# An attention stage written out, its sums dealt in two halves, its maxima finished in five operations

### Which function is being tuned?

```python
q = _fq_sym(q, axis=-1)          # rounded to 127 levels, each token and head with its own scale
k = _fq_sym(k, axis=-1)
v = _fq_sym(v, axis=2)
attn = jnp.einsum('bhqd,bhkd->bhqk', q, k)
attn = jax.nn.softmax(attn.astype(jnp.float32), axis=-1)
attn = _fq_unsigned(attn, axis=-1)   # rounded to 255 levels of each row's maximum
out = jnp.einsum('bhqk,bhkd->bhqd', attn, v)
```

### Which lines change?

The loops of the attention stage are written out: every octet is emitted with plain numbers, so the waits are on constants, addresses are constants, and the semaphore increments (`passed`) that stood behind the waits in the loops are gone. In a step the sums are made in two halves of 256 columns: the products and the first half follow the first pair of blocks of scores and maxima, the second half follows the second pair. Before, products and sums followed all four. The wait for the copied products of the unit before stands with the first product of a unit. The maxima are finished in five operations in place of eight: the parts are kept in float32, and the upper 16 bits of each, read as bfloat16, are subtracted from it to give the next; the transposition reads the upper halves.

```diff
+def high(x):
+    return x.bitcast(BF16)[:, 1::2]
...
-        m_part = sb("m_part", [P, SPLITS, QB], BF16)
+        m_part = sb("m_part", [P, SPLITS, QB], F32)
...
-            with eng.Fori(0, H - 1) as h:
-                for c in range(NC_):
-                    u = h * NC_ + c
-                    octet(u, NOCT - 2, u + 1, NOCT - 1, c)
-                    octet(u, NOCT - 1, u + 2, 0, c)
-                    for o in range(NOCT - 2):
-                        octet(u + 1, o, u + 2, o + 1, 1 - c)
+            for u in range(UNITS):
+                for o in range(NOCT):
+                    w, ow = divmod(u * NOCT + o + NOCT + 1, NOCT)
+                    octet(u, o, *((w, ow) if w < UNITS else (None, None)))
...
+            def weigh(s, u, o, j):
+                first, last = o == 0 and j == 0, False
+                if first and u > 0:
+                    pe.wait_ge(pv_copied, u)
                 pe.wait_ge(rounded, s + 1)
...
+            def add_up(o, j, half):
+                cols = slice(half * 256, half * 256 + 256)
                 for n in range(SUB):
-                    mm = pe.matmul(ps_o[32 * n:32 * n + VT, :], ones_z[:, :], y[:, j % YS, n * 512:(n + 1) * 512], start=False, stop=last)
-                mm.then_inc(z_done, 1)
+                    mm = pe.matmul(ps_o[32 * n:32 * n + VT, cols], ones_z[:, :], y[:, j % YS, n * 512 + half * 256:n * 512 + half * 256 + 256], start=False, stop=(o == NOCT - 1 and j == OCT - 1 and half == 1))
+                if half == 1:
+                    mm.then_inc(z_done, 1)
...
-                    for n in range(SUB):
-                        if u is not None:
-                            scores(u, o, j, n, c)
-                        if w is not None:
-                            if ow == 0 and 4 * j + n == 4 * TURN_AT + 2 and not is_int(w, 0):
-                                pe.wait_ge(m_copied, w)
-                                pe.sem_inc(passed[0], 1)
-                            maxima(w, ow, 4 * j + n)
-                    if u is not None:
-                        s = (u * NOCT + o) * OCT + j - LAG
-                        if j >= LAG:
-                            weigh(s, u, o, j - LAG, o == 0 and j == LAG, False)
-                            continue
...
+                    for half in range(2):
+                        for n in (2 * half, 2 * half + 1):
+                            if u is not None:
+                                scores(u, o, j, n)
+                            if w is not None:
+                                if ow == 0 and w > 0 and 4 * j + n == 4 * TURN_AT + 2:
+                                    pe.wait_ge(m_copied, w)
+                                maxima(w, ow, 4 * j + n)
+                        if s is not None and s >= 0:
+                            us, os_, js = lagging(s)
+                            if half == 0:
+                                weigh(s, us, os_, js)
+                            add_up(os_, js, half)
...
-                vec.tensor_scalar(nm[:, :], m[:, :], -1.0, LOG, ALU.mult, ALU.add).then_inc(m_step, 1)
+                vec.tensor_scalar(m_part[:, 0, :], m[:, :], -1.0, LOG, ALU.mult, ALU.add).then_inc(m_step, 1)
...
-                for s in range(SPLITS):
-                    vec.wait_ge(m_step, k0 + 3 + 2 * s)
-                    vec.tensor_copy(m_part[:, s, :], nm[:, :]).then_inc(m_step, 1)
+                for s in range(1, SPLITS):
+                    vec.wait_ge(m_step, k0 + 2 + s)
+                    vec.tensor_tensor(m_part[:, s, :], m_part[:, s - 1, :], high(m_part[:, s - 1, :]), ALU.subtract).then_inc(m_step, 1)
                     yield
-                    if s < SPLITS - 1:
-                        vec.wait_ge(m_step, k0 + 4 + 2 * s)
-                        vec.tensor_tensor(nm[:, :], nm[:, :], m_part[:, s, :], ALU.subtract).then_inc(m_step, 1)
-                        yield
```

More of the change, by code:

```diff
@@ L528, in attention @@
         normed, o_out = sem("normed"), sem("o_out")
-        passed = [sem(f"passed{n}") for n in range(4)]
         block = ctx.enter_context(nc.Block())
-        M_STEPS = 8
+        M_STEPS = 5
         QA_DMAS, KE_DMAS = SPLITS, 2 * SPLITS
@@ L535, in attention, with over @@
         INVERT_OCT, NORM_OCT = 2, 4
-        def over(eng, octet):
+        def over(octet):
             for ow in range(NOCT):
-                octet(None, None, 0, ow, None)
-            octet(None, None, 1, 0, None)
-            for o in range(NOCT - 2):
-                octet(0, o, 1, o + 1, 0)
-            with eng.Fori(0, H - 1) as h:
-                for c in range(NC_):
-                    u = h * NC_ + c
-                    octet(u, NOCT - 2, u + 1, NOCT - 1, c)
-                    octet(u, NOCT - 1, u + 2, 0, c)
-                    for o in range(NOCT - 2):
-                        octet(u + 1, o, u + 2, o + 1, 1 - c)
[L553 to L559, removed]
+                octet(None, None, 0, ow)
+            octet(None, None, 1, 0)
+            for u in range(UNITS):
+                for o in range(NOCT):
+                    w, ow = divmod(u * NOCT + o + NOCT + 1, NOCT)
+                    octet(u, o, *((w, ow) if w < UNITS else (None, None)))
         def bank(ow, b):
@@ L574, in _, with scores @@
         def _(pe):
-            def scores(u, o, j, n, c):
+            def scores(u, o, j, n):
                 s = (u * NOCT + o) * OCT + j
@@ L579, in scores @@
                     pe.wait_ge(exp_done, 2 * s + n // 2 + 1)
-                    pe.sem_inc(passed[0], 1)
                 mm = pe.matmul(ps_s[:, n // 2, n % 2 * 512:(n % 2 + 1) * 512], ke[o % 2][E0:E0 + EROWS, j * P:(j + 1) * P],
-                               qe[E0:E0 + EROWS, c, n * 512:(n + 1) * 512], start=True, stop=True)
+                               qe[E0:E0 + EROWS, u % NC_, n * 512:(n + 1) * 512], start=True, stop=True)
                 if n % 2 == 1:
@@ L596, in turn_maxima @@
                 pe.wait_ge(m_step, (w + 1) * M_STEPS)
-                pe.sem_inc(passed[0], 1)
                 if more:
                     pe.wait_ge(a_reduced, (w + 1) * (NOCT * BLOCKS) + 4 * TURN_AT - BANKS + 1 + BANKS)
-                    pe.sem_inc(passed[0], 1)
-                pe.transpose(ps_a[0][:, :].bitcast(BF16)[0:SPLITS * QB, 0:P], m_part[:, :, :].rearrange("p s b -> p (s b)"), ident_b[:, :]).then_inc(m_turned, 1)
-            def weigh(s, u, o, j, first, last):
+                pe.transpose(ps_a[0][:, :].bitcast(BF16)[0:SPLITS * QB, 0:P], high(m_part[:, :, :].rearrange("p s b -> p (s b)")), ident_b[:, :]).then_inc(m_turned, 1)
+            def weigh(s, u, o, j):
+                first, last = o == 0 and j == 0, False
+                if first and u > 0:
+                    pe.wait_ge(pv_copied, u)
                 pe.wait_ge(rounded, s + 1)
@@ L613, in weigh, with lagging, octet @@
                         pe.matmul(ps_o[32 * n:32 * n + VT, :], v_tile[o % 2][:, GRP * VT:(GRP + 1) * VT], minus_half[:, :], start=False, stop=False)
+            def add_up(o, j, half):
+                cols = slice(half * 256, half * 256 + 256)
                 for n in range(SUB):
-                    mm = pe.matmul(ps_o[32 * n:32 * n + VT, :], ones_z[:, :], y[:, j % YS, n * 512:(n + 1) * 512], start=False, stop=last)
-                mm.then_inc(z_done, 1)
-            def octet(u, o, w, ow, c):
+                    mm = pe.matmul(ps_o[32 * n:32 * n + VT, cols], ones_z[:, :], y[:, j % YS, n * 512 + half * 256:n * 512 + half * 256 + 256], start=False, stop=(o == NOCT - 1 and j == OCT - 1 and half == 1))
+                if half == 1:
+                    mm.then_inc(z_done, 1)
+            def lagging(s):
+                u, rest = divmod(s, KT)
+                return u, *divmod(rest, OCT)
+            def octet(u, o, w, ow):
                 if w is not None:
-                    if ow == 0 and not is_int(w, 1):
+                    if ow == 0 and w % NC_ == 0:
                         pe.wait_ge(kr_in, w // NC_ * 16 + 16)
-                        pe.sem_inc(passed[0], 1)
                     pe.wait_ge(qa_in[ow % 2], (w * (NOCT // 2) + ow // 2 + 1) * (QA_DMAS * 16))
-                    pe.sem_inc(passed[0], 1)
                 if u is not None:
@@ L627, in octet @@
                         pe.wait_ge(qe_in, u * 16 + 16)
-                        pe.sem_inc(passed[0], 1)
                         pe.wait_ge(m_in, (u + 1) * (SPLITS * 16))
-                        pe.sem_inc(passed[0], 1)
                     pe.wait_ge(ke_in[o % 2], (u * (NOCT // 2) + o // 2 + 1) * (KE_DMAS * 16))
-                    pe.sem_inc(passed[0], 1)
                 for j in range(OCT):
                     if j == TURN_AT:
-                        if w is not None and ow == 0 and not is_int(w, 0):
+                        if ow == 0 and w > 0:
@@ L636, in octet @@
                             turn_maxima(w - 1, True)
-                        if w is None and is_int(u, UNITS - 2):
+                        if u == UNITS - 2 and o == NOCT - 1:
```

(95 more changed lines are left out.)

25 lines of the change are left out of this document (6 added, 19 removed).

### What did one profiled run look like?

How to read it: one execution, slowest core, us unless ns; L and a number is a source line. 1 busy time by engine, 2 the same in 40 slices (tenths; PEclk the granted TensorE clock), 3 DMA queues, 4 the chain that set the end, 5 groups by cost and what they waited for, 6 DMA issues and landing times. The chain is left out here.

```text
span 8379.4 us, 165554 instructions
## 1 busy us (share of the span) xinstructions
PE 6973.5 (83%) x45636; PEld 2174.8 (26%) x45636; DVE 6101.4 (73%) x10204; ACT 5070.4 (61%) x5082; POOL 3995.6 (48%) x2258
## 2 busy tenths in 40 slices
PE   6783999889898988989898988889898995666666
PEld 4330222222222222222222222222222222333333
DVE  4338988888888888888888888888888822433333
ACT  3440377777777777767777777777777782233222
POOL 0110266666666666666666666666666670000000
PEclk7775699999999999999999999999999996777676
DMA  1221000000000000000000000000000001000000
GB/s 54 60 62 22 6 11 16 12 16 12 16 12 16 18 12 17 12 16 12 16 12 17 16 13 16 12 16 12 16 16 13 12 11 39 8 15 8 8 8 5
DMA packets 462708, 144.02 MB, mean 17 GB/s; under 512 B 349783, under 2 KB 437979, under 8 KB 460924
## 3 DMA queue, kind: packets, MB, share of 16 engines
q1 hardware_dynamic: 461820, 132.97, 7.6%
HBM read 88.11 MB, written 35.26 MB: 15 GB/s over the span
## 5 line engine op out<-in xcount | busy, mean ns | idle before, releaser
L792 DVE TENSOR_REDUCE mx<-ps_a 128x1 f32<-128x512 f32 x8192 | 5094.8, 683 | 756.1 <-PE ps_a L591 755.5
L692 ACT ACTIVATE y<-ps_s,sk_u 128x1024 f32<-128x1024 f32 x4096 | 4343.2, 1111 | 1568.6 <-PE ps_s L581 1566.9
L728 POOL TENSOR_SCALAR p_int<-y 128x2048 f16<-128x2048 f32 x2048 | 3890.1, 1899 | 2211.8 <-ACT y L692 2209.0
L591 PE MATMUL ps_a<-kr,qa 48*128 (+1 forms) x8192 | 2664.5, 389 | 590.2 <-DVE mx L792 463.2
L581 PE MATMUL ps_s<-qe,ke 57*128 57x512 bf16 x8192 | 2216.5, 383 | 95.7 <-issue 45.2
L615 PE MATMUL ps_o<-y,ones_z 128*32 128x512 f32 x16384 | 2150.8, 602 | 0.0
L581 PEld LDWEIGHTS ps_s<-qe,ke 57*128 57x128 bf16 x8192 | 610.9, 94 | 2136.0 <-issue 1883.2
L591 PEld LDWEIGHTS ps_a<-kr,qa 48*128 48x128 bf16 x8192 | 641.2, 94 | 1851.1 <-issue 1696.0
L610 PE MATMUL ps_o<-p_int,v_tile 128*32 128x512 f16 x8192 | 826.0, 393 | 1.1 <-POOL p_int L728 1.1
L615 PEld LDWEIGHTS ps_o<-y,ones_z 128*32 128x32 f32 x16384 | 503.1, 110 | 220.9 <-issue 11.2
L610 PEld LDWEIGHTS ps_o<-p_int,v_tile 128*32 128x32 f16 x8192 | 210.1, 93 | 510.9 <-issue 506.7
(11 more groups left out here) (250 smaller groups left out, 3300.4 us busy)
## 6 DMA issues: line engine op xcount, KB each, us to landing
ke<-k_code_T SPq DMA_DIRECT2D x768, 32.0 KB
k_real_T<-k_real_s SPq DMA_DIRECT2D x32, 384.0 KB, 2.8
kr<-k_real_T SPq DMA_DIRECT2D x16, 768.0 KB, 7.7
qa<-q_code_T SPq DMA_DIRECT2D x768, 8.0 KB, 1.6
ke<-k_inv_T SPq DMA_DIRECT2D x768, 6.0 KB
v_tile<-v_int SPq DMA_DIRECT2D x256, 36.0 KB, 2.4
k_x<-ctx SPq DMA_DIRECT2D x32, 256.0 KB, 2.8
q_real_T<-q_real_s SPq DMA_DIRECT2D x16, 384.0 KB, 2.8
```

The lines of the kernel that those rows point to most:

```text
L591: pe.matmul(ps_a[bank(ow, b)][:, :], qa[ow % 2][:, t * P:(t + 1) * P], kr[:, w // NC_ % 2, kb * 512:(kb + 1) * 512], start=True, stop=True ...
L692: act.activation(y[:, j % YS, half * (QC // 2):(half + 1) * (QC // 2)], ps_s[:, half, :], ACT.Exp, scale=sk_u[:, c, o * OCT + j:o * OCT + ...
L728: pool.tensor_scalar(p_int[:, j % YS, :], y[:, j % YS, :], HALF, 1.0, ALU.add, ALU.mult).then_inc(rounded, 1)
L792: vec.tensor_reduce(mx[:, ow * QA + t, kb:kb + 1], ps_a[bank(ow, b)][:, :], AX.X, ALU.max).then_inc(a_reduced, 1)
```

### What were the times without the change?

| | us |
|---|---|
| median of 3 runs | 8386.75 (8385.15 to 8387.36) |
| the profiled execution, its span | 8381.16, 8379.4 |
| PE busy | 6973.5 (83%) |
| DVE busy | 6101.4 (73%) |
| ACT busy | 5070.4 (61%) |
| POOL busy | 3995.6 (48%) |
| maxima, line 792, x8192: busy, idle before | 5094.8, 756.1 (755.5 until PE) |
| exponentials, line 692, x4096: busy, idle before | 4343.2, 1568.6 |
| granted TensorE clock, 3000 to 5000 us | 0.98 of full speed |

### What did the forecast say?

VectorE was to become the bound at 2.42 us a step or a little over, taken as 2.46. Off 8387 us came 614 us for the steps and 60 us for the casts, 674 in all: about 7710 us, range 7600 to 7980.

### What happened to the run time?

Run time went down by 8.2%.

The changed kernel takes 7701.2 us (median of 4 runs, 7698.44 to 7702.82) where the kernel before takes 8387.06 us (4 runs beside it); the ratio is 0.9181 with a 95% interval of 0.9165 to 0.9197. That is 686 us less.

The account below looks back on a forecast made before the run.

Parts of the forecast that it names:

- TensorE's order starved VectorE: Attention steps: one 1.03 us run of products and sums delays the next scores, leaving VectorE idle 0.28 us a step.
- The step's new period: Attention steps: VectorE becomes the bound, period 2.46 us in place of 2.76, 0.30 us off 2048 steps, 614 us.
- What part of the change that comes from: Attention steps: the shorter period, 614 us in all, was put down to dealing the sums in two halves.
- The loops' ends and register waits: Attention loops: called few beside the step's gain and left out, with no size given.
- straight code of the loop's length already streams: Attention code: written out it is no larger per step than the loop's body of 128 steps, which already streams.
- The casts, 60 us: Turn of the maxima: three casts go away, 1.9 us in each of 32 units, 60 us.
- The slower kernel, halves as dear as the whole: Sums on TensorE: each half costs 1.03 us through weight loads, step 2.90 us, about 8670 us; slower: 0.07.
- The chain through the rounding: Products behind the first pair, nearer GpSimd's rounding (1.90 us, behind exponentials of 2.12 us): almost no slack left.

### Why was the prediction right, and where its terms were off?

The forecast was 7710 us, and the kernel took 7701.2. The main cause is the one that was named: TensorE's order starved VectorE, and the sums dealt in two places end that. With everything else of the change in place, the products and the two halves of the sums set one after the other behind the four blocks of a step gave 8066.2 us; dealt between the pairs of blocks, 7701.2. That is 365 us by their place alone, and the half width does nothing by itself (8066.2 against 8071.3 us with whole sums). In the kernel before, with only the sums dealt, the gain was 466 us (8382.6 to 7916.8).

- **The step's new period.** Forecast: 2.46 us in place of 2.76, 0.30 us over 2048 steps, 614 us. Measured over an octet (eight steps) with the wait at its border: 22.32 / 8 = 2.79 us and 19.92 / 8 = 2.49 us, 0.30 us less, over the 31 units between the first and the last turn of the maxima 595 us. Right in the difference; both periods were taken 0.03 us too short, the first because the rows of one step leave out the octet's border, the second because 32 reductions take 19.55 us in the changed kernel and wait 0.37 us at the border, where they took 19.23 and 0.17 us with maxima alone.
- **What part of the change that comes from.** The forecast gave it all to the dealing. With the engines written out and the sums undealt, an octet already falls from 22.32 to 21.72 us, since TensorE goes on 0.09 us sooner after a bank is released; in the loops, dealing alone brings it to 20.00 us. The two are not added: once VectorE is the bound, writing out saves 0.08 us an octet (20.00 to 19.92) and no longer 0.60. Over 31 units that is 20 us in place of 149 us, and the larger part of why writing out brought 312 us without the dealing (there with the moved wait) and 142 us behind it.
- **The loops' ends and register waits, "few", left out.** This term was mis-sized. With the sums dealt and the wait moved, TensorE stands idle some 3.5 us after each of the loop's 14 jumps, and VectorE loses 86 us there in all; with the register waits and what wasn't followed up, writing out was worth 142 us. The Trainium skill, in Runtime: NRT & Kernel Launch, section Instruction fetch mechanics, says that a taken branch out of the fetched pages forces a fetch before execution goes on. The trace agrees: at 13 of the 14 jumps a packet of 16 KB of the instruction queue q8 starts within 0.1 us of the moment at which TensorE falls idle. (That q8 feeds TensorE is seen from the kernels written out: with whole sums it moves 335 such packets, with both halves in the same place 463.) The remark that straight code of the loop's length already streams was right: no such stall is in the changed kernel.
- **The moved wait**, not in the forecast at all: TensorE now waits for ScalarE's copy of the products just ahead of the first products of the next unit, with two blocks of scores and maxima already made. In the loops this brought 74 us (7916.8 to 7843.0), 50 of them within the units; in the kernel written out putting the wait back costs 19 us.
- **The casts, 60 us.** This step failed. The forecast let the three casts' 1.9 us a turn go away in full. With the eight operations put back in the changed kernel it took 7699.2 us, as much as with five. The 627 ns of a cast was a mean of one that takes 1.56 us and two of 0.16 us, and the long time passed to the subtraction that now stands at the place of the first cast (1.65 us). The short operations fall ahead of an idle time of VectorE in the turn, which took up the difference (1.20 us without them, 0.95 us with them).
- **What was given back.** With the sums dealt in the loops, the part of a unit outside its undisturbed octets grew from 8.8 to 11.6 us, some 90 us over the units; that VectorE and TensorE now wait for each other in the turn of the maxima is argued from the rows, not tried by itself. So dealing alone brought 466 us, 148 us less than the 614 us of the forecast. This and the missing 60 us are made up by the unforeseen 74 and 142 us, which is how the sum came within 9 us. The good agreement of the total is in part luck; that of the steady state is not.
- **The slower kernel, halves as dear as the whole.** The forecast's way to some 8670 us was that half of the sums takes as long as the whole. Refuted: eight records of 256 columns take 0.60 to 0.64 us, where eight of 512 took 1.03 us. Its price was not worked out rightly either: a second run of 1.03 us in a step with 2.52 us of work would make some 3.5 us, not 2.90.
- **The chain through the rounding.** The forecast saw that almost no slack is left between the rounding and the products. In the trace of before, from 960 to 6050 us, the weight load of the products waited for the rounding 3 times, 0.9 us in all; in after, from 750 to 6100 us, it waits 1246 times:

```profile
PEld ps_o L600 <- POOL p_int L715: 458.0, 1246, 0.5
...
DVE mx L775 <- PE ps_a L580: 163.8, 326, 9.3
```

(Engine, tile and line, whom it waited for, us in total, times, longest.) It is 0.37 us at a time, and VectorE, which sets the pace, has blocks in its banks meanwhile: it waits 326 times in all, so this wait costs little yet.

### What carries over to other kernels?

Where an engine feeds another through a few buffers, look at the longest run of work that feeds nobody, not at the busy shares: here neither engine was full, and the run of 1.03 us only had to be cut into pieces that the three banks could bridge. Parts of a change don't add up: writing the loops out was worth 0.60 us an octet while TensorE set the pace and 0.08 us once VectorE did. Before an operation's mean is counted as a gain, look at the single ones: a mean of 627 ns was one long wait and two short operations, and the wait stayed when the operation went.

### What did the runs show of the hardware?

- A short stall of TensorE can cost a second time. In the changed kernel's turn of the maxima TensorE waits 0.96 and 1.36 us for banks; then a matmul of 512 columns takes some 0.60 us in place of 0.39. The busy times and granted clock of two stretches, one undisturbed and one behind that wait (us, busy and count of PE, PEld, DVE, ACT, POOL; PEclk, DMA share, GB/s):

```profile
3010.00:3050.00 40.00, 39.86 (x460) 11.55 (x456) 38.82 (x64) 35.63 (x33) 30.51 (x17) 1.00 0.09 19
3093.00:3099.00 6.00, 5.16 (x33) 1.08 (x33) 4.12 (x9) 1.75 (x2) 0.69 (x2) 0.53 0.00 0
```

  The clock is granted at 1.00 and then at 0.53, near the lower of its two levels (1.2 of 2.4 GHz). The fall is not certain: with the wait for the copied products put back, four units that follow one another (1286.6 to 1941.7 us) kept 1.00 behind the same two waits. There the matmul took 0.39 us, the reductions of the turn went on without an idle time (so whether five operations in place of eight would pay there is open), and a unit took 163.8 us; the units with a fall took 165.3 to 166.8 us. So the fall costs some 1.5 to 3 us a unit. Behind the loop's jump, with 3.5 us idle, the clock is 0.56 over 3119.5 to 3126.5 us in the kernel with sums dealt and the wait moved.
- Some small operations of VectorE, subtractions, multiplications and casts of 128x16 elements, wait for GpSimd's rounding to end. In a turn of the maxima of the changed kernel the first subtraction of 128x16 elements, which takes 1.65 us where the second takes 0.16, ends at 3091.53 + 1.65 = 3093.18 us, the rounding beside it at 3091.26 + 1.90 = 3093.16; with eight operations the first cast, of 1.66 us, ends at 3091.92, its rounding at 3091.89. From 1000 to 6000 us of the changed kernel all 30 first subtractions meet a rounding under way and take 1.65 us, and all 30 second ones meet none and take 0.16 us. Reductions out of PSUM beside such a rounding keep their 0.68 us, and a reciprocal of 128x16, with one input, its 0.24 us. The Trainium skill, in SBUF — State Buffer, section Who interferes with whom, says that VectorE's operations with two SBUF inputs, and casts in some modes, share a port with GpSimd, which whoever starts first holds to its end; the trace agrees for the subtraction and the cast, with ends 0.02 and 0.03 us apart.
- Where four groups of 32 output rows take float32 sums, halving the columns brings the run of eight records from 1.03 to 0.60 or 0.64 us, although the weight loads of the kernel doubled from 16384 to 32768; and set one after the other the halves cost no more than whole sums did (8066.2 against 8071.3 us, an octet 21.74 against 21.72 us).
